# Five graphs in flight in shared buffers, and the third layer's neighbour rows by way of device memory

## The edit

There are five slots instead of four. To make room, buffers are shared: `hn` is the same buffer as `val`; `val2` lies in the pair of `qT` and `kT`, and the adjacency matrix is loaded into `kT`; the constants that are used once at the start lie in the last slot's `z` and `pT`. The steps `rwa0` and `rwa1` are gone. In their place the sync engine's queue writes the `asrc` columns of a graph (256 nodes x 4 heads) to a tensor in device memory (`wr2`) and reads it back to all partitions (`br2`) into the upper half of `pT`; `z2_0` and `z2_1` read it there, every fourth element for one head. `ev2_1`, which fills that half of `pT`, waits for `z2_0`. Loads, stores and the new transfers now stand in the same searched order as the other steps, and the weights are waited for one by one. All planned times, and with them the order on each engine and the spare turns, are new.

```diff
-    SLOTS = range(4)
+    SLOTS = range(5)
...
-        adj_in = per_slot("adj_in", [P, T, N], i32)
-        hn = per_slot("hn", [P, T, D + 4])
-        val2 = per_slot("val2", [P, T, FH])
-        qT = per_slot("qT", [P, C, N])
-        kT = per_slot("kT", [P, C, N])
+        qkT = per_slot("qkT", [P, 2, C, N])
...
+        hn = val
+        val2 = [q[:].rearrange("p t c n -> p t (c n)") for q in qkT]
+        adj_in = [q[:, 1].bitcast(i32) for q in qkT]
+        qT, kT = [q[:, 0] for q in qkT], [q[:, 1] for q in qkT]
+        terms = [m[:, 2:4].rearrange("p h t n -> p (h t n)") for m in pT]
...
+        passing = nc.dram_tensor("passing", [len(SLOTS), N * HEADS2], fp32, kind="Internal").ap()
...
                 if g >= len(SLOTS):
-                    sp.wait_ge(pool_steps[s], at["masks", g - len(SLOTS)])
-                sp.dma_start(adj_in[s][:], adj_v[g]).then_inc(adj_loaded[s], 16)
+                    sp.wait_ge(pe_steps[s], at["s2_0", g - len(SLOTS)])
+                    sp.wait_ge(pe_steps[s], at["s2_1", g - len(SLOTS)])
+                sp.dma_start(adj_in[s], adj_v[g]).then_inc(adj_loaded[s], 16)
...
-            for g in range(G):
+            for name, g in turns("SP"):
                 s = g % len(SLOTS)
...
+                elif name == "wr2":
+                    sp.wait_ge(dve_steps[s], at["xv0", g])
+                    sp.wait_ge(dve_steps[s], at["xv1", g])
+                    sp.dma_start(passing[s].rearrange("(t p h) -> p t h", p=P, h=HEADS2), cols[s][:, :, 0, :]).then_inc(
+                        passed_out[s], 16)
+                elif name == "br2":
+                    sp.wait_ge(passed_out[s], 16 * (g // len(SLOTS) + 1))
+                    sp.dma_start(terms[s], passing[s].partition_broadcast(P)).then_inc(passed_in[s], 16)
+                elif name == "store":
+                    sp.wait_ge(dve_steps[s], at["ad4", g])
+                    sp.dma_start(out_v[g], x_run[s][:]).then_inc(stored[s], 16)
...
-                elif name in ("rwa0", "rwa1"):
-                    pe.wait_ge(dve_steps[s], at["xv0", g])
-                    pe.wait_ge(dve_steps[s], at["xv1", g])
-                    for i in range(2):
-                        h = 2 * int(name[-1]) + i
-                        done = spread(b, i, lambda t: cols[s][:, t, 0, h:h + 1])
...
                 elif name in ("z2_0", "z2_1"):
                     n = int(name[-1])
                     dve.wait_ge(pool_steps[s], at["dt", g])
-                    dve.wait_ge(pe_steps[s], at[f"rwa{n}", g])
-                    scores(s, lambda h: halves(bank(f"rwa{n}", g))[:, h % 2, :], mask_t[s], (2 * n, 2 * n + 1),
-                           cols[s][:, :, 1, 2 * n:2 * n + 2])
+                    dve.wait_ge(passed_in[s], 16 * (g // len(SLOTS) + 1))
+                    scores(s, lambda h: terms[s].rearrange("p (n h) -> p h n", h=HEADS2)[:, h], mask_t[s], (2 * n, 2 * n + 1), cols[s][:, :, 1, 2 * n:2 * n + 2])
...
                 elif name in ("ev2_0", "ev2_1"):
+                    if name == "ev2_1":
+                        dve.wait_ge(dve_steps[s], at["z2_0", g])
```

More of the change, by code:

```diff
@@ L60, in four_graph_layers @@
         w2_sb = sb("w2_sb", [P, CH, D + 2])
[L61 to L64, removed]
         b1_bc = sb("b1_bc", [P, FH])
@@ L109, in four_graph_layers @@
         h1T = [m[:].rearrange("p (k a) t n -> p k a t n", a=2)[:, :, 0] for m in pT]
+        products = z[-1][:].rearrange("p h t n -> p (h t n)")
+        a0_bc, att2_bc = pT[-1][:, 0], pT[-1][:, 1]
+        att1_bc = pT[-1][:, 2:4].rearrange("p i t n -> p i (t n)").rearrange("p i (h f) -> p i h f", h=HEADS2)
         ps = ctx.enter_context(nc.psum_tensor("ps", [P, 8, 512], fp32))
@@ L118, in four_graph_layers @@
         TIMES = {
[27 rows of a table removed]
-        }
-        START = (0.0, 40.91, 81.6, 122.38, 163.12, 203.92, 244.6, 285.3, 326.03, 366.69, 407.38, 448.19, 488.85,
-            529.56, 570.26, 610.97, 651.69, 692.39, 733.1, 773.84, 814.48, 855.25, 895.89, 936.56, 977.21, 1018.07,
-            1058.7, 1099.35, 1139.98, 1180.78, 1221.5, 1261.91)
[28 rows of a table added]
+        }
+        START = (0.0, 38.38, 77.3, 115.92, 154.1, 193.01, 231.45, 270.05, 308.72, 347.24, 385.85, 424.45, 463.05,
+            501.6, 540.19, 578.74, 617.34, 655.98, 694.51, 733.07, 771.7, 810.23, 848.84, 887.42, 925.9, 964.69,
+            1002.97, 1041.6, 1080.07, 1118.39, 1157.13, 1195.77)
         OWN = {
[96 rows of a table removed]
[125 rows of a table added]
         }
         SPARE_TURNS = {
[4 rows of a table removed]
+            ("hT0", 0): 50, ("ou0", 1): 9, ("hT1", 0): 9, ("tz0", 0): 9, ("tz1", 0): 3, ("tz2b", 29): 4,
+            ("ou3", 29): 3, ("pj3", 30): 15, ("tz2_0", 31): 6, ("tz3b", 30): 5, ("rw4", 31): 28, ("tz3b", 31): 9,
         }
@@ L264, in four_graph_layers @@
             "su0": ((ONE, "oe"),), "wo": ((ONE, "aw"),),
-            "xl0": ((TWO, "xv0"),), "xl1": ((TWO, "xv1"),), "rwa0": ((ONE, "z2_0"),), "rwa1": ((ONE, "z2_1"),),
+            "xl0": ((TWO, "xv0"),), "xl1": ((TWO, "xv1"),),
             "tz2_0": ((TWO, "ev2_0"),), "tz2_1": ((TWO, "ev2_1"),), "s2_0": ((ONE, "el0"),), "s2_1": ((ONE, "el1"),),
@@ L270, in four_graph_layers @@
         }
-        ONCE = ("col0", "col1", "col2")
+        ONCE = ("col0", "col1", "col2", "lwv", "lwo", "lw1", "lw2")
         nth = {name: n for n, name in enumerate(name for who in TIMES for name, _ in TIMES[who])}
@@ L280, in turns @@
             for _, g, _, name in sorted((planned(name, g), g, tau[name], name) for name, _ in TIMES[who] for g in range(G)):
-                if g == 0 or name not in ONCE:
+                if g == 0 if name in ONCE else g >= 2 or name not in ("xi", "aj"):
                     yield name, g
         at = {}
-        for who in TIMES:
+        for who in ("PE", "DVE", "ACT", "POOL"):
             count = [0 for s in SLOTS]
@@ L316, in four_graph_layers @@
         w0_in, w1_in, w2_in = sem("w0_in"), sem("w1_in"), sem("w2_in")
-        qkvo_in, rows_in = sem("qkvo_in"), sem("rows_in")
+        qk_in, v_in, o_in, rows_in = sem("qk_in"), sem("v_in"), sem("o_in"), sem("rows_in")
         ident_made = sem("ident_made")
@@ L320, in four_graph_layers @@
         adj_loaded, x_loaded, stored = sems("adj_loaded"), sems("x_loaded"), sems("stored")
+        passed_out, passed_in = sems("passed_out"), sems("passed_in")
         pe_steps, dve_steps = sems("pe_steps"), sems("dve_steps")
@@ L323, in four_graph_layers @@
         STEP_OF = {"PE": pe_steps, "DVE": dve_steps, "ACT": act_steps, "POOL": pool_steps}
-        steps_of = {name: STEP_OF[who] for who in TIMES for name, _ in TIMES[who]}
+        steps_of = {name: STEP_OF[who] for who in STEP_OF for name, _ in TIMES[who]}
         dve_inner, pool_inner = sems("dve_inner"), sems("pool_inner")
@@ L363, in _ @@
             load_adj(1)
-            weight(wq_sb[:], wq, qkvo_in)
-            weight(wk_sb[:], wk, qkvo_in)
-            load_x(2)
-            load_adj(2)
-            weight(wv_sb[:], wv, qkvo_in)
-            weight(wo_sb[:], wo, qkvo_in)
-            load_x(3)
-            load_adj(3)
-            for half in range(2):
-                weight(w1_sb[:, :, half, 0:D], w1[:, half * D:(half + 1) * D], w1_in)
-            weight(w2_sb[:, :, 0:D], w2, w2_in)
-            for g in range(G):
-                s = g % len(SLOTS)
-                if g + len(SLOTS) < G:
-                    load_adj(g + len(SLOTS))
-                    load_x(g + len(SLOTS))
-                sp.wait_ge(dve_steps[s], at["ad4", g])
-                sp.dma_start(out_v[g], x_run[s][:]).then_inc(stored[s], 16)
+            weight(wq_sb[:], wq, qk_in)
@@ new lines, in _ @@
+            weight(wk_sb[:], wk, qk_in)
+            for name, g in turns("SP"):
+                s = g % len(SLOTS)
+                if name == "lwv":
+                    weight(wv_sb[:], wv, v_in)
+                elif name == "lwo":
+                    weight(wo_sb[:], wo, o_in)
+                elif name == "lw1":
+                    for half in range(2):
+                        weight(w1_sb[:, :, half, 0:D], w1[:, half * D:(half + 1) * D], w1_in)
+                elif name == "lw2":
+                    weight(w2_sb[:, :, 0:D], w2, w2_in)
+                elif name == "aj":
+                    load_adj(g)
+                elif name == "xi":
+                    load_x(g)
+                elif name == "wr2":
[9 more added lines that the diff above has]
+                    sp.dma_start(out_v[g], x_run[s][:]).then_inc(stored[s], 16)
@@ L382, in _ @@
             for s in SLOTS:
-                sp.wait_ge(stored[s], 16 * (G // len(SLOTS)))
+                sp.wait_ge(stored[s], 16 * len(range(s, G, len(SLOTS))))
         @block.gpsimd
@@ L397, in _ @@
             for s in SLOTS:
-                op.memset(val[s][:, :, D + 2:D + 3], 1.0)
-                made = op.memset(hn[s][:, :, D:D + 1], 1.0)
+                made = op.memset(val[s][:, :, D + 2:D + 3], 1.0)
             made.then_inc(ident_made, 1)
```

(31 more changed lines are left out.)

## What the kernel has to compute

```python
h = relu(layernorm(x)); x = x + L0(h, adj)   # one head, softmax over columns
h = relu(layernorm(x)); x = x + L1(h, adj)   # 8 heads of 32, q k v, softmax over rows
h = relu(layernorm(x)); x = x + L2(adj, h)   # GAT, 4 heads of 128, then a second GAT of one head
h = relu(layernorm(x)); x = x + L3(h, adj)   # one head
```

```python
xl   = (x @ W1).reshape(B, N, H, F)                       # H = 4, F = 128
asrc = einsum('bnhf,hf->bnh', xl, att_src)
adst = einsum('bnhf,hf->bnh', xl, att_dst)
e    = leaky_relu(asrc[:, :, None, :] + adst[:, None, :, :], 0.2)
e    = where(mask[..., None], e, -1e9)
attn = softmax(e, axis=1)                                 # over the source nodes
out  = einsum('bsdh,bshf->bdhf', attn, xl)
```

## Where the time went without the edit

| | |
|---|---|
| time, median of 3 runs | 1360.37 us (1357.9 to 1361.15) |
| the profiled execution: time, span | 1359.31 us, 1357.6 us |
| TensorE matmul busy | 1298.3 us (96%) |
| TensorE weight load busy (overlaps) | 1062.6 us (78%) |
| ScalarE busy | 1017.8 us (75%) |
| VectorE busy | 935.8 us (69%) |
| GpSimd busy | 858.5 us (63%) |
| TensorE in the chain that ended last | 83% |
| mean busy share of the DMA engines, first of 40 slices, then the others | 0.6, then under 0.1 |

### Its profile

The page is one execution under the profiler, slowest core; times in us unless marked ns, Lnnn a source line. Parts: engine busy times, 40 slices in busy tenths (PEclk is TensorE's granted clock), DMA queues, the critical chain, the costliest instruction groups (busy, mean ns, idle before and its releaser), DMA issues.

```text
span 1357.6 us, 26997 instructions
## 1 busy us (share of the span) xinstructions
PE 1298.3 (96%) x8696; PEld 1062.6 (78%) x8696; DVE 935.8 (69%) x3896; ACT 1017.8 (75%) x2785; POOL 858.5 (63%) x1873
## 2 busy tenths in 40 slices
PE   6889999999999999999999999999999999999987
PEld 5677778788887888878878888787878878777776
DVE  3456676677777777777777777777777777777664
ACT  1578777788777778877777887777887777788752
POOL 4556666676766666666667676666767666676551
PEclk9999999999999999999999999999999999999999
DMA  6000000000000000000000000000000000000000
GB/s 198 1 1 1 25 24 1 25 25 25 25 24 1 25 25 25 24 24 25 1 24 25 25 25 25 18 7 25 25 25 25 24 8 18 25 24 9 1 0 32
DMA packets 30270, 30.97 MB, mean 23 GB/s; under 512 B 1969, under 2 KB 29745, under 8 KB 30129
## 3 DMA queue, kind: packets, MB, share of 16 engines
q1 hardware_dynamic: 28544, 27.53, 6.5%
q10 hardware_dynamic: 1584, 1.71, 0.5%
HBM read 20.84 MB, written 8.39 MB: 22 GB/s over the span
## 4 chain that ended last, share of the span: by engine, by line
PE 83%; ACT 9%; DVE 3%; issue 2%; POOL 2%; DMA 1%; SPq 0%; POOLq 0%; DVEq 0%
PE ps L501 14%; PE ps L513 11%; PE ps L604 9%; PE ps L631 8%; PE ps L563 8%; PE ps L622 8%; PE ps L520 6%; PE ps L592 5%; PE ps L576 5%; PE ps L555 4%; PE ps L507 3%; ACT z L728 2%; PE ps L541 2%; ACT z L658 2%; ACT hT L686 2%
## 5 line engine op out<-in xcount | busy, mean ns | idle before, releaser
L430 POOL TENSOR_SCALAR z<-z,rec 128x256 f32<-128x256 f32 x768 | 355.2, 483 | 129.3 <-DVE rec L878 98.0
L734 ACT ACTIVATE z<-z,neg_max 128x256 f32<-128x256 f32 x512 | 254.1, 501 | 15.5 <-DVE neg_max L867 14.0
L867 DVE CUSTOM_DVE_ANT_0 z<-ps,mask_n 128x256 f32<-128x256 f32 x512 | 186.2, 419 | 97.3 <-PE ps L576 90.4
L501 PE MATMUL ps<-ident,z 128*128 128x128 f32 x1792 | 236.1, 275 | 9.6 <-POOL z L430 8.0
L501 PEld LDWEIGHTS ps<-ident,z 128*128 128x128 f32 x1792 | 200.8, 141 | 43.3 <-POOL z L430 16.1
L802 DVE CUSTOM_DVE_ANT_0 z<-ps,mask_t 128x256 f32<-128x256 f32 x384 | 141.2, 418 | 26.6 <-PE ps L507 24.3
L658 ACT ACTIVATE z<-z,cols 128x256 f32<-128x256 f32 x320 | 137.6, 497 | 12.2 <-DVE neg_max L809 9.9
L722 ACT ACTIVATE pT<-ps 128x1024 f32<-128x1024 f32 x128 | 129.0, 1010 | 8.8 <-PE ps L501 7.4
L728 ACT ACTIVATE z<-z,neg_max 128x256 f32<-128x256 f32 x256 | 126.5, 496 | 1.1
L413 POOL TENSOR_SCALAR var_eps<-mean_var 128x2 f32<-128x2 f32 x128 | 24.8, 194 | 156.6 <-DVE mean_var L834 151.4
L604 PE MATMUL ps<-w_sb,hT 128*128 128x260 f32 x512 | 120.7, 389 | 0.6 <-ACT hT L686 0.6
(11 more groups left out here) (90 smaller groups left out, 2798.8 us busy)
## 6 DMA issues: line engine op xcount, KB each, us to landing
x_in<-in_x SPq DMA_DIRECT2D x32, 256.0 KB, 3.2
adj_in<-in_adj SPq DMA_DIRECT2D x32, 256.0 KB, 3.0
out<-x_run SPq DMA_DIRECT2D x32, 256.0 KB, 2.2
w_sb<-in_L_gnn_W SPq DMA_DIRECT2D x3, 256.0 KB, 7.9
w_sb<-in_L_gnn_W SPq DMA_DIRECT2D x1, 512.0 KB, 7.5
a_bc<-in_L_gnn_a ACTq DMA_DIRECT2D x2, 128.0 KB, 4.8
att_bc<-in_L_gnn_att_src ACTq DMA_DIRECT2D x1, 256.0 KB, 6.3
att_bc<-in_L_gnn_att_dst ACTq DMA_DIRECT2D x1, 256.0 KB, 8.4
```

The lines of the kernel that those rows point to most:

```text
L430: made = op.tensor_scalar(z[s][:, h % 4, t, :], z[s][:, h % 4, t, :], factor(h, t), 0.0, ALU.mult, ALU.add)
L501: done = tr(halves(b)[:, m, t * P:(t + 1) * P], z[s][:, h % 4, t, m * P:(m + 1) * P], ident[:])
L734: made = fn(z[s][:, h % 4, t, :], z[s][:, h % 4, t, :], ACT.Exp, scale=-1.0, bias=neg_max1[s][:, h, t:t + 1], accum_out=sum1[s][:, h, t:t ...
L867: made = v.tensor_tensor_reduce(out=z[s][:, j, t, :], in0=halves(bank(f"S{f}", g, j))[:, t, :], in1=mask_n[s][:, t, :], scale=-1.0, scalar ...
```

## A guess before measuring

TensorE was taken to set the pace at 40.0 us per graph; 1.6 us less gives 38.4 us, and 32 times that plus 75 us of filling and draining makes 1304 us, range 1282 to 1326.

## Timing with the edit

Run time went down by 5.1%.

| | before | after |
|---|---|---|
| time, median | 1359.42 us (1357.9 to 1361.15) | 1289.57 us (1288.28 to 1293.55) |
| ratio to before, 95% interval | | 0.9491 (0.9466 to 0.9515) |
| span of the profiled execution | 1357.6 us | 1291.8 us |
| matmul busy | 1298.3 us (96%) | 1243.9 us (96%) |
| TensorE in the chain that ended last | 83% | 66% |

The account below looks back on a forecast made before the run.

Parts of the forecast that it names:

- the transposes: Eight transposes per graph leave TensorE, those spreading the four heads' columns over the partitions for the third layer: 1.3 us per graph.
- the gaps: TensorE's idle time in mid-run, 0.65 us per graph; about half of it was to close.
- TensorE sets the pace: In the middle of the run TensorE, busy for 196.77 of 200 us, limits the time per graph, 40.0 us before.
- Five graphs in flight: With two fewer bank takers, the fifth graph should close about half of TensorE's gaps; it also gives the trip 38 us slack.
- The round trip: Small write to device memory and broadcast read, beside TensorE: 5 to 6 us per graph, within 38 us of slack.
- The strongest way to end slower: Shared buffers or in-order transfer queue let the 5.4 us trip reach TensorE every graph: 43.8 us, 1477 us; slower chance 0.05.
- reading the terms with a stride: VectorE's eight score passes read SBUF instead of PSUM: at twice 418 ns, 3.3 us more on 29 per graph, below 38.
- Filling and draining: Start and end of the run, beyond 32 times the time per graph: about 78 us before, about 75 us forecast.

## Review

### Why the prediction came out as it did

The forecast was 1304 us with a range of 1282 to 1326, and 1289.57 us was measured, 70 us less than before. Direction and range held; two terms of the sum were wrong in opposite directions, and a third was somewhat low. That the middle came within 14 us is in part luck: the transposes were put 0.45 us per graph too high and the gaps 1.0 us too low.

**The main cause** is TensorE's time per graph, in two parts. The pace, the time from one graph to the next in the middle of the run, fell from 39.88 to 37.73 us. With eight useless transposes per graph added to the kernel after, it was 38.58 us (and 1314.66 us in all), so the transposes that left for device memory are worth 0.85 us per graph. The other 1.30 us come from the new order of the five slots: with the spreading put back on TensorE and everything else as after, the pace was 38.59 us and the time 1334.64 us against 1361.16 for the kernel before in the same comparison.

**TensorE sets the pace.** This held. The eight added transposes, 27 us over 32 graphs, came out in the time with 25.1 us, while VectorE was busy for 78% and ScalarE for 82% of the middle of that run.

**The transposes were put at 1.3 us per graph.** They are worth 0.85. The term was taken from the group's busy time, 32.1 us for 200, 0.16 us each. Busy time holds the run-out of the pipeline at the end of each short step, in which the next step is already under way: a step of two such transposes is busy for 0.38 us, and the next step starts 0.22 us after it. The chain had the right price: eight transposes in 0.87 us.

**The gaps were put at 0.3 us per graph**, half of the 0.65 us in which TensorE was seen idle. This is the step that failed: order and slots gave 1.30 us. Idle time was too small a measure of what the waits cost, as the run-out of the last transpose ahead of a wait counts as busy and the products behind it start more slowly. In the kernel before TensorE waited twice in each graph for ScalarE's copy out of PSUM. It was idle for 0.25 us ahead of `k` (the key products of the second layer) and for 0.31 us ahead of that layer's scores, 0.56 of the 0.65 us. From start to start of its instructions the two places cost 0.41 and 0.50 us, and `k` took another 0.1 us. In the new order steps of other graphs stand in these places, and 0.1 us of this is left: 0.9 of the 1.30 us.

A count over all of TensorE's records of 300 to 1100 us agrees with the whole: what their starts lie further apart than is usual for their shape comes to 2.2 us per graph in the kernel before and to 0.9 us with the new order and the spreading on TensorE. The other 0.4 us stands at two places of the kernel before where one group of transposes follows another (0.24 and 0.16 us); no run tested these. That such a wait sets the pace is shown: with the transposes of `h` that `k` reads (`hT1`) moved directly in front of it, 0.69 us of waiting came back, the pace rose by 1.20 us and the kernel took 1318.13 us. This was a harder wait than that of the kernel before, which had four transposes of other graphs in it. With these transposes, `k` and the query products `q` all moved in front of the scores, a new wait for GpSimd came in too, and the kernel took 1390.79 us.

**Five graphs in flight.** The forecast put the closing of the gaps down to five graphs in flight and fewer steps that take PSUM banks. The fifth slot by itself closes none: five slots in the old order took 1365.55 us, ratio 1.0034 (1.0023 to 1.0045). By the plan the slot is a condition of the order, though no run had the new order with four slots: by the planned times a graph's stay from its first step on TensorE (`hT0`) to its last (`ou4`) went from 160.6 us, just under four of the old spacing of 40.7, to 184.1 us, 4.8 of the new spacing of 38.6. With four slots `hT0` of the fourth graph behind would stand ahead of the `ou4` that gives its buffer up.

**The round trip** was put at 5 to 6 us and hidden. With the trip alone in the old order it took 5.85 us, and in the kernel after none of the four computing engines waits for it from 300 to 1100 us. The strongest way to end slower, the trip reaching TensorE in every graph, was priced at 1477 us. With the trip alone, in the old order, it happened: 6.2 us of waiting per graph, and 1603.46 us. What the price lacked above all was the clock. Around the end of a wait the granted clock was 0.62 over 6.7 us, so TensorE ran part of that at the lower of its two levels (1.2 in place of 2.4 GHz), which cost another 2.5 us per graph. The Trainium skill, "TensorE: Matmul & The Clock Gate", section "What's actually happening", says that activity releases the throttle and idleness brings it back; this trace agrees: TensorE was idle for 6.18 us, and then came the 0.62.

**VectorE** was granted up to twice the time for reading the terms with a stride. It took 633 ns in place of 418, and it costs nothing at this pace: the kernel with the spreading back on TensorE, whose score passes read PSUM, and the kernel with eight useless transposes, whose passes read SBUF, had paces of 38.59 and 38.58 us.

**Filling and draining** was put at 75 us and took 84.4 (81.4 before) in the profiled execution, which was the longest of four; for the median it is about 80 us, an estimate that takes the same pace. Towards the end TensorE has less to do, 43.7 of the 50 us from 1200 us on, and the clock falls there too: sixteen products of L670 that take 3.49 us in the middle took 5.30 us at 1246 us, at a granted clock of 0.70.

In sum: 32 times 38.4 plus 75 was forecast; 32 times 37.73 plus 84.4 is the span of 1291.8 us.

### What to carry to other kernels

When one engine is 98% busy, its idle share is not the limit of what a better order can give: here 0.56 us of idle time at two waits stood for 1.0 us per graph. The chain of waits finds the places where work leaves the engine, but its detours (1.44 us here) are too large a measure where the engine ran other steps meanwhile. Measure such a place from start to start in the engine's own timeline, against the spacing of a run without a break, then see whether another graph's step can stand there. Price work taken off a pipelined engine by its spacing in a long run (here 0.106 us per transpose), not by the busy time of a short group. A detour through device memory is free only in an order that leaves room for it: the same transfer was part of a gain of 70 us in one order and a loss of 242 us in the other.

### What the runs showed of the hardware

A score pass of 256 elements takes 418 to 421 ns when its first operand comes from PSUM and about 605 ns (594 to 618, with the trip alone in the old order) when it comes from SBUF, one element in four. Two operands from SBUF are not the reason by themselves, as this row of the kernel before shows, an operation of the same kind and size with both operands in SBUF and no stride:

```profile
L923 DVE CUSTOM_DVE_ANT_0 z<-hn,w_bc 128x256 f32<-128x256 f32 x84 | 30.0, 413 | 0.0
```

(In the kernel after the same operation had a median of 490 ns, so what runs beside it may matter too; but of all strided passes of both kernels the fastest took 583.) That leaves the stride of 16 bytes as the likely cause; no run read the terms without it. The Trainium skill, "SBUF — State Buffer", in the section "Door 1: The DMA port swizzle", says that SBUF is read in lines of 16 bytes and that each access that crosses to a new line pays; the numbers agree with it.

GpSimd's time rises as well. Its normalisation pass `val<-x_run` in the kernel after, and the same pass with the spreading back on TensorE, 300 to 1100 us:

```profile
L496 POOL TENSOR_SCALAR val<-x_run,rstd,shift 128x256 f32<-128x256 f32 x84 | 64.5, 771 | 4.8
```

```profile
L503 POOL TENSOR_SCALAR val<-x_run,rstd,shift 128x256 f32<-128x256 f32 x80 | 43.9, 553 | 4.6
```

The pass takes 771 ns on average in the kernel after, with single ones up to 1747 ns at a median of 554, and 553 ns when the score passes read PSUM. All 30 of its 84 passes that took more than 620 ns ran at the same time as a score pass with both operands in SBUF. The kernel before fits this: 21 of its 82 passes took 852 to 859 ns, and each of them ran beside L923, which also reads two operands from SBUF. The Trainium skill, "SBUF — State Buffer", in the section "Who interferes with whom", says that a VectorE instruction with two SBUF inputs contends with a GpSimd instruction that reads SBUF, and that the ports the two share are held as an exclusive lock. A mean far above the median, made by a few long ones, agrees with this.
